# Column blocks of 496, 496, 496, 348 and 348 in place of five equal ones

### What is the reference?

```python
h = gelu(embedding @ W0 + b0); h = gelu(h @ W1 + b1)
att = softmax(h @ W2 + b2)
agg_w = einsum('bk,koi->boi', att, weight[..., 0]); agg_b = att @ bias_k
y = einsum('boi,bih->boh', agg_w, x) + agg_b[:, :, None]
base_out = einsum('bsd,od->bso', y, W_base) + b_base
weights = sparsemax(einsum('bsd,ed->bse', y, W_router) + b_router)
h = einsum('bsd,edr->bser', y, lora_A)
out = x + base_out + einsum('bser,bse,ero->bso', h, weights, lora_B)
```

### Which lines change?

Blocks 0, 1 and 2 become 496 columns wide and blocks 3 and 4 348; WMAX, the width of the tiles and of the warm-up matmuls, goes from 438 to 496. The ring holds 18 chunks (9 pairs) in place of 20. The eight kernels (kern) and the split routed rows (hwt_hi, hwt_lo) share one place in SBUF. The order of the instructions on each engine stays.

```diff
--- before.py
+++ after.py
@@ -26,8 +26,9 @@
 
 
 COLS = RT + DOUT
-BLOCKS = -(-COLS // BANK)
-WIDTH = [2 * (COLS // 2 // BLOCKS + (n < COLS // 2 % BLOCKS)) for n in range(BLOCKS)]
+WIDTH = [496, 496, 496, 348, 348]
+BLOCKS = len(WIDTH)
+assert sum(WIDTH) == COLS
 WMAX = max(WIDTH)
 START = [sum(WIDTH[:n]) for n in range(BLOCKS)]
 LEAD = [RT] + [0] * (BLOCKS - 1)
@@ -40,7 +41,7 @@
 SINGLES = 6
 PAIRS = CHUNKS // 2
 NP = NW // 2
-RING = 20
+RING = 18
 RPAIRS = RING // 2
 LORA_PIECES = DOUT // BANK
 
@@ -117,8 +118,12 @@
         u_lo = sb("u_lo", [P, BATCH, WMAX], F32R)
         mix_hi = sb("mix_hi", [P, BATCH, CH], F32R)
         mix_lo = sb("mix_lo", [P, BATCH, CH], F32R)
-        hwt_hi = sb("hwt_hi", [ER, BATCH, CH], F32R)
-        hwt_lo = sb("hwt_lo", [ER, BATCH, CH], F32R)
+
+        at = -(-nc.sbuf_base // 32) * 32
+        sb("kern_place", [P, KERN, CH])
+        kern = nc.alloc_sbuf_tensor_at("kern", [P, KERN, CH], F32, offset=at)
+        hwt_hi = nc.alloc_sbuf_tensor_at("hwt_hi", [ER, BATCH, CH], F32R, offset=at)
+        hwt_lo = nc.alloc_sbuf_tensor_at("hwt_lo", [ER, BATCH, CH], F32R, offset=at + BATCH * CH * 4)
         wsum_hi = sb("wsum_hi", [P, WMAX], F32R)
         wsum_lo = sb("wsum_lo", [P, WMAX], F32R)
         w_first = sb("w_first", [P, 2, WMAX])
@@ -126,7 +131,6 @@
         bias_bc = sb("bias_bc", [P, DOUT])
         acc = sb("acc", [P, 2, WMAX])
         wsum_bc = sb("wsum_bc", [P, 2, WMAX])
-        kern = sb("kern", [P, KERN, CH])
         mix = sb("mix", [P, BATCH, CH])
         low = sb("low", [P, BATCH, RT])
         hw = sb("hw", [P, BATCH, ER])
```

### What does the profiler show before the change?

The page is one execution under the profiler, slowest core; times in us unless marked ns, Lnnn a source line. Parts: engine busy times, 40 slices in busy tenths (PEclk is TensorE's granted clock), DMA queues, the critical chain, the costliest instruction groups (busy, mean ns, idle before and its releaser), DMA issues.

```text
span 235.3 us, 2818 instructions; the slowest of 8 cores (232.1 to 235.3 us)
## 1 busy us (share of the span) xinstructions
PE 226.2 (96%) x1129; PEld 211.5 (90%) x1129; DVE 146.8 (62%) x199; ACT 74.5 (32%) x116; POOL 1.2 (0%) x15
## 2 busy tenths in 40 slices
PE   7899999999999999999999999999999999999980
PEld 5898899999999999999999999999999999999960
DVE  1679999659899579994975664554742947111110
ACT  2588469950343233332131160112303101000000
POOL 1000000000000000000000000000000000000000
PEclk9999999999999999999999999999999999999997
DMA  5999999900799312958484423342241031101011
GB/s 140 278 315 325 311 329 314 298 26 0 171 295 308 120 53 39 286 174 176 117 192 118 147 76 113 118 152 76 79 159 69 0 114 41 38 0 38 3 38 39
DMA packets 17653, 33.43 MB, mean 142 GB/s; under 512 B 1504, under 2 KB 14568, under 8 KB 17384
## 3 DMA queue, kind: packets, MB, share of 16 engines
q1 hardware_dynamic: 15768, 30.61, 43.1%
q10 hardware_dynamic: 1872, 2.63, 4.0%
HBM read 29.05 MB, written 4.19 MB: 141 GB/s over the span
## 4 chain that ended last, share of the span: by engine, by line
PE 94%; DMA 2%; ACT 0%; DVE 0%; issue 0%; DVEq 0%
PE ps L717 30%; PE ps L718 30%; PE ps L719 30%; DMA res<-in_w_tiles 2%; PE ps L727 2%; PE ps L752 0%; PE ps L751 0%; ACT w_hi L339 0%; ACT u_hi L339 0%; PE ps L861 0%; PE ps L858 0%; PE ps L828 0%; DVE res L627 0%; PE ps L790 0%; DVEq L97 0%
## 5 line engine op out<-in xcount | busy, mean ns | idle before, releaser
L717 PE MATMUL ps<-w_hi,x_hi 128*128 128x436 f32 (+1 forms) x316 | 114.8, 363 | 0.0
L719 PE MATMUL ps<-w_hi,x_lo 128*128 128x436 f32 (+1 forms) x316 | 114.2, 361 | 0.0
L718 PE MATMUL ps<-w_lo,x_hi 128*128 128x436 f32 (+1 forms) x316 | 114.2, 361 | 0.0
L719 PEld LDWEIGHTS ps<-w_hi,x_lo 128*128 128x128 f32 x316 | 59.5, 188 | 3.5
L717 PEld LDWEIGHTS ps<-w_hi,x_hi 128*128 128x128 f32 x316 | 59.6, 188 | 3.4
L718 PEld LDWEIGHTS ps<-w_lo,x_hi 128*128 128x128 f32 x316 | 59.5, 188 | 3.4
L339 ACT ACTIVATE w_hi<-w_raw 128x872 fp32r<-128x872 f32 (+1 forms) x33 | 30.3, 935 | 49.6 <-DVE res L627 26.4
L460 DVE TENSOR_TENSOR w_lo<-w_raw,w_hi 128x872 fp32r<-128x872 f32 (+1 forms) x33 | 35.1, 1063 | 6.3 <-ACT w_hi L339 6.3
L487 DVE TENSOR_TENSOR acc<-acc,w_raw 128x872 f32<-128x872 f32 (+1 forms) x29 | 30.8, 1061 | 4.7 <-DMA w_raw<-in_w_tiles 4.7
L627 DVE TENSOR_TENSOR res<-ps,res 128x436 f32<-128x436 f32 (+3 forms) x21 | 11.6, 562 | 31.5 <-PE ps L719 30.9
L460 DVE TENSOR_TENSOR u_lo<-ps,u_hi 128x876 fp32r<-128x876 f32 (+2 forms) x12 | 10.6, 912 | 29.5 <-ACT u_hi L339 29.5
(11 more groups left out here) (100 smaller groups left out, 123.4 us busy)
## 6 DMA issues: line engine op xcount, KB each, us to landing
w_raw<-in_w_tiles SPq DMA_DIRECT2D x21, 436.0 KB, 4.4
w_raw<-in_w_tiles SPq DMA_DIRECT2D x12, 438.0 KB, 15.6
res<-in_x_rows SPq DMA_DIRECT2D x3, 872.0 KB, 7.1
x_raw<-in_x_t SPq DMA_DIRECT2D x5, 512.0 KB, 13.8
x_raw<-in_x_t SPq DMA_DIRECT2D x6, 256.0 KB, 6.7
out<-res SPq DMA_DIRECT2D x7, 218.0 KB, 2.9
w_first<-in_w_tiles SPq DMA_DIRECT2D x3, 436.0 KB, 8.4
res<-in_w_tiles SPq DMA_DIRECT2D x5, 219.0 KB, 6.5
```

The source lines that it names most:

```text
L717: mm(dst, a_hi, m_hi, start=start, stop=False)
L718: mm(dst, a_hi, m_lo, start=False, stop=False)
L719: return mm(dst, a_lo, m_hi, start=False, stop=stop)
```

### How long did it take before?

| what | value |
|---|---|
| median of 3 runs | 237.65 us (237.5 to 237.96) |
| the profiled execution | 237.12 us, span 235.3 us on core 4 |
| TensorE busy | 226.2 us, 96% of the span |
| VectorE, ScalarE busy | 146.8 us, 74.5 us |
| TensorE's waits | 1.5 us for the first w_hi, 1.1 us for the constants, 0.6 us for the last u_hi |
| W pairs, issue to landing | 4.4 us (436 KB), 15.6 us (438 KB) |

### What happened to the run time?

The kernel needs nearly the same time, 0.39% less.

The kernel after takes 236.65 us (median of 20 runs, 234.84 to 238.34), the kernel before 237.45 us (median of 20 runs). The ratio is 0.9961, 95% interval 0.9942 to 0.998: faster by 0.4%, or about 0.9 us. The profiled execution took 236.35 us with a span of 234.6 us on core 0.

What follows compares the result with a forecast made beforehand. The prediction took TensorE to bound the kernel, busy for 226.2 of 235.3 us. Its terms, 0 steady, -0.3 tail, +0.15 first chunk and -0.4 shorter gap, gave 237.1 us, 80% range 235.6 to 237.9.

Steps and rivals of the forecast that it cites:

- the steady stretch: TensorE's steady work over the five blocks: three wider blocks gain what two narrower lose, a sum of 0.
- the start: Time before steady work: 0.15 us more for the first chunk of W, 0.4 us less, weighted, for a shorter gap.
- The line between 302 and 436 columns: Spacing of TensorE's stationary loads: about 0.43 ns per column plus 0.01 us per matmul; 0.224 us at 496, 0.160 at 348.
- The tail: After the last chunk: splits, last products, last add and store get shorter at 348 columns, 0.3 us less.
- the wider first chunk of W: At the start, the first load of W grows from 438 to 496 columns, which may cost 0.15 us.
- a shorter gap after the warm-up: Before the first products, less idling may keep TensorE's clock up: about 1.5 us at 3 in 10, weighted 0.4 us.
- the step on the ring: One pair fewer in the ring brings no new wait: a pair has 7.7 us at least, its load lands in 4.4.
- the forecast way to slower: Narrow blocks outrun the 18-chunk ring and splits before the last two blocks: waits of some 1.3 us, 238.6 us; slower 0.13.

### Why was the prediction right, and which step failed?

The forecast was 237.1 us, in a range of 235.6 to 237.9, with 0.50 on faster by over 0.2%. The kernel takes 236.65 us, 0.4% less than before. The direction and the range held, but the nearness of the number is in part luck: the steady stretch, forecast at 0, gave 0.96 us, and the start, forecast to give 0.25 us, cost 0.35 us. The two misses have opposite signs.

- **The main cause: the steady stretch, forecast as exactly 0.** The step said that the time of a matmul is a straight line in its columns, so that three blocks gain what two lose. It missed where the moving operand (the chunk of W) starts in SBUF. The five blocks of before are 438 and 436 columns wide and their chunks stood 1752 bytes apart, so half of them began 8 bytes off a multiple of 16; at 436 columns these cost 2.4 ns more per matmul. With tiles of 496 columns they stand 1984 bytes apart and all begin on one. Putting the equal widths back and keeping the new layout left blocks 1 to 4 at 177.89 us instead of 178.65: 0.76 us from the layout alone, the larger part of the 0.96 us that the stretch gained at equal work. Setting only the stride of the old kernel to 1760 bytes took block 3 from 43.44 to 43.21 us; moving the new kernel's ring by 8 bytes took it from 36.19 to 36.58 us and cost 1.5 us over four blocks. That kernel took 243.56 us where the kernel before took 241.8 us on the same chip, both with spells of a lower clock.
- The Trainium skill has this in "SBUF — State Buffer", section "Specifications (TRN2)": cachelines of 16 bytes, and each cross to a new line pays a penalty. The traces agree in where a price is paid: the surplus (the distance between two matmul starts over columns / 2.4 per ns) at 436 columns is 2.4 ns higher 8 bytes off, where the operand touches 110 lines and not 109, and at 438 columns, which touch 110 from either start, no such difference is seen. The number of lines does not give the size: with nothing else running, 438 columns stood 199.1 ns apart and 436 columns 8 bytes off 200.5 ns, both with 110 lines.
- **The widths themselves** gave the rest of the stretch, about 0.2 us. The line between 302 and 436 columns gave 0.224 us at 496 and 0.160 us at 348; measured were 0.2247 and 0.1587 us. The surplus is 13.7 ns at 348, 16.5 ns at 436 in the new layout and 18.0 ns at 496. A line alone would give exactly 0, so the small rest comes from its unevenness, which no run explains. By the Trainium skill ("TensorE: Matmul & The Clock Gate", section "Wait — 56ns, not 53.3ns?") back-to-back matmuls stand N / 2.4 GHz and about 2.5 ns apart at any width. By that the widths would change nothing; here, in float32 halves with a new stationary tile each time, the surplus is 11 to 19 ns and grows with the width, and the measurement decides.
- **The tail, forecast at -0.3 us, was right.** From the last split to the end of the last add it is 2.11 us instead of 2.41 us; with the widths back at 436 it was 2.41 us again. What follows, from the last add's end to the end of the span, varies by more than that between cores (3.9 to 5.7 us before, 4.2 to 7.3 us after, in one execution each): a core of the new kernel that ended its last add 1.5 us before the slowest one still finished only 0.1 us before it. So a gain of some cores at the start need not show in the time.
- **The start was under-priced.** Forecast were 0.15 us for the wider first chunk of W; the first products of the cores without waits behind them began 0.39 us later. The hoped-for 0.4 us from a shorter gap after the warm-up did not come: the warm-up ended 0.4 us later, at 5.6 us, but the first chunk was later by as much, so the gap on four of eight cores was 1.1 to 1.6 us (0.9 to 1.5 us before) and three of them ran the twelve first products mostly at the 1.2 GHz pace, until 10.4 to 10.9 us. With 11 instead of 8 wide warm-up matmuls no core of two runs had a matmul at the 1.2 GHz pace behind 7.1 us; a gain in time from that is not shown.
- **No new wait from the ring of 18.** TensorE's waits are the same three as before (1.1, 1.1 and 0.6 us on the slowest core), as the step on the ring said; the forecast way to slower did not occur. The step had one time too long: it gave a pair of chunks 7.7 us at the least, while the eight pairs of a 348-column block went by in 36.19 us, 4.5 us each.

The sum as measured, for cores with no wait in block 0: +0.39 us for the later first product, about -0.04 us in the rest of the first chunk at equal work, -0.96 us in the stretch at equal work, -0.30 us in the tail: -0.91 us, against -0.9 us from the ratio.

### What carries over to other kernels?

When a kernel is bound by back-to-back matmuls, a change of tile width is also a change of stride: check whether every moving operand still starts on a multiple of 16 bytes, and pad the place (here from 438 to 440 columns) if not. In the old kernel that gave 0.2 us in each of two blocks of 436 columns and nothing in one of 438. Read the distance of matmul starts by place in the ring and not only by shape; an average over good and bad starts looks like a fixed cost per matmul and puts a straight line through the wrong points. A straight line through two widths can't see a gain of 1 ns per matmul, and at a thousand matmuls that is 1 us.

### What did the runs show of the hardware?

- A float32 moving operand of 436 columns that starts 8 bytes off a multiple of 16 costs 2.4 ns more (18.7 against 16.2 ns over columns / 2.4 per ns). With the ring of the new kernel moved by 8 bytes, it was 1.8 ns at 348 columns and 2.0 ns at 496. With nothing else running, 8 bytes off cost 2.0 ns at 436 columns, and 16, 32, 64 or 128 bytes off moved it by -0.5 to 0.3 ns.
- These distances repeat to 0.02 ns in the mean from core to core and from chip to chip: block 3 of the new kernel took 36.19 us on every core of the profiled run and of both runs with eleven warm-up matmuls, so differences of a tenth of a per cent can be read from one trace where run times scatter by 1.5%.
- In all profiled runs the pace of TensorE doubled either between 4.3 and 7.7 us or only at 9.5 to 11.1 us. Where the warm-up still ran when it rose, a later gap of 1 to 2 us did no harm: one core of the new kernel had risen at 5.0 us, idled for 1.6 us from 5.4 us on and then did its twelve products in 2.8 us instead of 4.6.
- On both chips of the experiments the granted clock stood at 0.8125 for spells of 3 to 24 us, mostly in the first 125 us and more on one die than on the other; the kernel before took 4.4 and 4.6 us longer there (241.8 and 242.03 against 237.45 us).
